# Relative terms as one-pass products, output layers over two blocks of rows, and a new set-up and order

**Trace summary.** One profiled execution on the slowest core, in us unless ns is written; L12 is line 12 of the kernel. 1 busy time (PEld: TensorE's weight loads), 2 busy tenths in 40 slices (PEclk: granted clock), 3 DMA queues, 4 the chain that ended last, 5 costly groups with the idle time before them and its releaser, 6 DMA issues.

```text
span 900.5 us, 15570 instructions
## 1 busy us (share of the span) xinstructions
PE 775.0 (86%) x5670; PEld 677.1 (75%) x5670; DVE 457.3 (51%) x1114; ACT 334.8 (37%) x724; POOL 135.1 (15%) x241
## 2 busy tenths in 40 slices
PE   5359989989988998998899899886868899999990
PEld 3347867877877886887688688675757899999990
DVE  3172465675765767356576756655354422222223
ACT  5103134443442442334145244233336344444430
POOL 5000000001201111020112102102121321212210
PEclk9965789998997997589699799869989799999996
DMA  7890762102102111010211120073832111111116
GB/s 223 215 223 10 168 160 80 38 18 75 55 23 70 46 37 56 25 52 20 72 46 36 36 75 25 28 211 98 256 80 83 55 41 41 46 41 40 42 36 218
DMA packets 56032, 72.16 MB, mean 80 GB/s; under 512 B 6371, under 2 KB 45119, under 8 KB 55703
## 3 DMA queue, kind: packets, MB, share of 16 engines
q1 hardware_dynamic: 52550, 64.17, 26.2%
q0 software_dynamic: 3408, 7.02, 2.3%
HBM read 27.26 MB, written 23.17 MB: 56 GB/s over the span
## 4 chain that ended last, share of the span: by engine, by line
PE 72%; DVE 16%; issue 3%; SPq 2%; DMA 2%; ACT 2%; POOL 2%; DVEq 0%; ACTq 0%; POOLq 0%
PE ps L2070 8%; PE ps L1727 7%; PE ps L1728 6%; PE ps L1769 6%; PE ps L2053 6%; PE ps L2054 6%; PE ps L1912 3%; PE ps L1813 3%; PE ps L1885 3%; DVE max_rows_a L1212 3%; PE ps L1851 3%; PE ps L1936 3%; PE ps L1837 3%; DVE den L1232 3%; PE ps L1732 2%
## 5 line engine op out<-in xcount | busy, mean ns | idle before, releaser
L2053 PE MATMUL ps<-rows_t,w_tile 97*128 97x128 f32 x468 | 91.1, 276 | 2.1 <-DVE rows_t L1442 2.1
L2054 PE MATMUL ps<-rows_t,w_tile 96*128 96x128 f32 x468 | 90.5, 274 | 0.0
L2070 PE MATMUL ps<-w_exp,hid_t 128*128 x468 | 85.0, 333 | 1.9 <-DVE y_out L1450 1.4
L1274 DVE TENSOR_REDUCE max_b<-ps 128x3 f32<-128x384 f32 x96 | 48.9, 550 | 68.7 <-PE ps L1953 67.4
L1769 PE MATMUL ps<-s_q,rel_w 128*128 128x96 f32 x512 | 80.3, 319 | 2.1 <-DMA s_q<-staged_a 1.1
L1433 DVE COPY w_tile<-w_exp 96x768 f32 x39 | 21.7, 556 | 114.6 <-PE ps L2054 112.9
L2070 PEld LDWEIGHTS ps<-w_exp,hid_t 128*128 128x128 f32 x468 | 76.9, 194 | 3.4 <-issue 3.3
L1769 PEld LDWEIGHTS ps<-s_q,rel_w 128*128 128x128 f32 x512 | 73.8, 207 | 3.1 <-DMA s_q<-staged_a 1.7
L839 ACT ACTIVATE probs_a<-ps 98x392 f32<-98x392 f32 x96 | 47.9, 499 | 75.2 <-PE ps L1840 72.9
L2053 PEld LDWEIGHTS ps<-rows_t,w_tile 97*128 97x128 f32 x468 | 72.9, 191 | 3.0 <-DVE rows_t L1442 3.0
L2054 PEld LDWEIGHTS ps<-rows_t,w_tile 96*128 96x128 f32 x468 | 71.0, 191 | 0.0
(11 more groups left out here) (224 smaller groups left out, 1676.0 us busy)
## 6 DMA issues: line engine op xcount, KB each, us to landing
xs_dram<-blank SPq DMA_DIRECT2D x32, 388.0 KB, 8.9
w_exp<-in_e_w SPq DMA_DIRECT2D x16, 576.0 KB
ks_a<-staged_a SPq DMA_DIRECT2D x32, 192.0 KB, 3.4
qs_b<-staged_b SPq DMA_DIRECT2D x32, 192.0 KB, 3.0
ks_b<-staged_b SPq DMA_DIRECT2D x32, 192.0 KB, 3.2
tile_x<-xs_dram SPq DMA_DIRECT2D x39, 97.0 KB, 1.9
w_exp<-y_dram SPq DMA_DIRECT2D x8, 384.0 KB, 5.8
rel_w<-in_rel_tables SPq DMA_DIRECT2D x1, 1792.0 KB, 9.6
```

Of the source, the lines that this page charges most:

```text
L1274: ins = dv.tensor_reduce(max_b3[:, h, :], BANK_C[:, h % 3, 0:384].rearrange("p (a k) -> p a k", a=3), AX.X, ALU.max, negate=True).then_inc ...
L2053: pe.matmul(dst, w1_tile[t % 2][:, 0, cols], rows_t[t % 2][:, 0, :], start=True, stop=False)
L2054: ins = pe.matmul(dst, w1_tile[t % 2][0:DC, 1, cols], rows_t[t % 2][0:DC, 1, :], start=False, stop=True)
L2070: ins = pe.matmul(TILE_Y[:, 0:D], hid_t[t % 2][:, f, :], w_exp[:, bass.ds(e, 1), 2 * MLP + f * D:2 * MLP + (f + 1) * D].rearrange("p e d - ...
```

**Timings so far.**

- median of the runs: 903.49 us
- span of the profiled execution: 900.5 us
- TensorE busy: 775.0 us (86%)
- VectorE busy: 457.3 us (51%)
- ScalarE busy: 334.8 us (37%)
- GpSimd busy: 135.1 us (15%)
- TensorE share of the chain that ended last: 72%
- VectorE share of that chain: 16%
- idle time of L1813, of it on maxima (DVE max_rows_a): 19.0 us, 12.3 us
- granted clock, 0 to 60 us, 60 to 100, 180 to 260, 700 to 800: 0.94, 0.50, 0.94, 0.96

**Computes.**

```python
# layer A: windows of 14x14 of the padded 28x28 image, 12 heads of 16
qkv = win.reshape(Bn, N, D) @ qkv_w + qkv_b
attn = einsum('bqc,bkc->bqk', q * scale, k)
Rh, Rw = rel_pos_h[coords], rel_pos_w[coords]
rel_h = einsum('bhwc,hkc->bhwk', r_q, Rh)
rel_w = einsum('bhwc,wkc->bhwk', r_q, Rw)
attn = softmax(attn + rel_h[..., None] + rel_w[..., None, :])
x = shortcut + (attn @ v) @ proj_w + proj_b
x = x + gelu(norm(x) @ fc1_w + fc1_b) @ fc2_w + fc2_b
# layer B: 8 sequences of 256 tokens, causal, 12 heads of 16
t = t + attention(norm(t)) @ lin_w.T + lin_b
# experts: softmax gate, top 2 of 8, gates renormalised
t = t + sum_e combine[:, e] * (gelu(norm(t) @ w1[e] + b1[e]) @ w2[e] + b2[e])
```

**Patch.** The relative tables and queries become one-pass (F32R) operands: queries and tables are each split in a high and a low part and stacked on 128 partitions (high and low queries twice), so that one product of 128 rows gives the sum. The tables are loaded compactly, and split on ScalarE and VectorE in the first step. The normalisation of layer A works on transposed blocks, as that of layer B did, with a reciprocal of the 8 row sums; the results of three groups are packed in two blocks of rows, so that the output layers of A and B have two products for each half of the tokens in place of three. To get the tokens in image order, the value products of layer A write their results in place, the 60 outer positions in two pieces (28 and 32). Constant rows of keys and queries are brought by DMA, not copied by ScalarE and VectorE; the padding keys are computed in place and not by way of a scratch tensor. The blank fill of xs_dram is replaced by one blank tile early and eight indirect scatters behind each expert's last row at the end of routing. Buffers of layer A are released by earlier semaphores, the normalisation is cut in two (statistics, application), and the pieces of a, b, c, d are issued in another order on every engine; for the tiles the order is the same from about the fifth on. The core of the diff:

```diff
-PAIRS, GROUPS = HEADS // 2, HEADS // 4
+PAIRS, GROUPS, PACKS = HEADS // 2, HEADS // 4, 2
...
-            rel_w = sb("rel_w", [P, 2 * WS, P])
+            rel_w = sb("rel_w", [P, 2 * WS, P], F32R)
...
-            s_q = sb("s_q", [P, PAIRS, TOK])
+            staged_a = sb("staged_a", [DC, 8, TOK])
+            s_q = sb("s_q", [P, PAIRS, TOK], F32R)
...
+        def table_blocks(s, rows):
+
+            h, w = slice(s + REL, s + REL + WS), slice(s + REL + WS, s + REL + 2 * WS)
+            return tuple((slice(to, to + n), cols, raw[rows, at:at + n, cols]) for to, n, cols, raw, at in (
+                (0, WS, h, rel_raw, 0), (WS, 24 - WS, w, rel_raw, WS), (24, 2 * WS - 24, w, rel_rest, 0)))
 
...
+        def each_slot(dst, src, n):
+
+            return tuple((dst[r + REL:r + SLOT, :, :].bitcast(F32), src[0:SLOT - REL, 0:n].unsqueeze(1).to_broadcast(
+                [SLOT - REL, HEADS, n])) for r in (0, SLOT))
...
+        def by_packs(dst, src):
+
+            first = [(r, 0, r, r // SLOT) for r in range(0, P, REL)]
+            second = [(r + HD, 0, r, 2 * (r < SLOT)) for r in range(0, P, REL)]
+            third = [(0, 1, 0, 1), (REL, 1, REL, 1), (SLOT, 1, SLOT, 2), (SLOT + REL, 1, SLOT + REL, 2)]
+            return [(dst[r:r + HD, pack], src[at:at + HD, g]) for r, pack, at, g in first + second + third] + [
+                (dst[r + HD:r + REL, 1], src[r + HD:r + REL, 0]) for r in range(0, P, REL)]
...
             def queries_in_a(i):
-                sp.wait_ge(qh_a, i + 1)
-                if i == 0:
-                    sp.wait_ge(rel_in, REL_IN)
-                for e in range(2):
-                    sp.dma_start(s_q[SLOT * e:SLOT * e + HD, :, :], staged_a[:, e, :]).then_inc(q_in_a, 16)
+                for part, ready, staged in ((0, qh_a, 0), (1, ql_a, 6)):
+                    sp.wait_ge(ready, i + 1)
+                    for e in range(2):
+                        for twice in range(2):
+                            first = SLOT * e + REL * twice + HD * part
+                            sp.dma_start(s_q[first:first + HD, :, :].bitcast(F32), staged_a[:, staged + e, :]
+                                         ).then_inc(q_in_a, 16)
 
             def keys_in_a(i):
                 if i:
-                    sp.wait_ge(av_a, GROUPS * i)
+                    sp.wait_ge(sc_a, HEADS * i)
                 for ready, part in ((kh_a, 0), (kl_a, 1)):
                     sp.wait_ge(ready, i + 1)
                     for r in (0, SLOT):
...
+            def blank_ends(i):
+                gp.wait_ge(blanks_at, 1)
+                for e in range(NE):
+                    gp.indirect_dma_start(
+                        out=xs_dram, out_offset=bass.IndirectOffsetOnAxis(ap=blank_at[:, e:e + 1], axis=0),
+                        in_=blank[:, :], in_offset=None).then_inc(blanked, 16)
...
+            def tables_high(i):
 
                 if i == 0:
-                    ac.wait_ge(rows_in, 16)
-                    ac.copy(ks_a[REL:SLOT, :, :], key_rows(REL, KEYS))
-                    ac.copy(ks_b[REL:SLOT, :, :], key_rows(REL, TOK))
+                    ac.wait_ge(rel_in, REL_IN)
+                    ac.wait_ge(tables_clear, 1)
+                    for s in (0, SLOT):
+                        rows = slice(s, s + REL)
+                        for to, cols, raw in table_blocks(s, rows):
+                            ac.activation(rel_w[rows, to, cols], raw, ACT.Copy)
+                        ac.activation(rel_w[rows, 0:WS, s:s + REL], rel_raw[rows, 0:WS, s:s + REL], ACT.Copy
+                                      ).then_inc(rel_set, 1)
+
...
+            def tables_low(i):
+
+                if i == 0:
+                    dv.wait_ge(rel_in, REL_IN)
+                    dv.wait_ge(tables_clear, 1)
+                    for s in (0, SLOT):
+                        rows = slice(s + REL, s + SLOT)
+                        for to, cols, raw in table_blocks(s, rows):
+                            ins = dv.tensor_copy(rel_tmp[rows, to].bitcast(F32R), raw)
+                        after(ins)
+                        for to, cols, raw in table_blocks(s, rows):
+                            ins = dv.tensor_tensor(rel_w[rows, to, cols], raw, rel_tmp[rows, to], ALU.subtract)
+                        ins.then_inc(rel_set, 1)
...
 
                 def go(i):
                     done = GROUPS * i + g + 1
-                    src = BANK_Z[:, 0:TOK]
+                    blocks, packed = (t[:, :].rearrange("p (t c) -> p t c", c=32) for t in (o_heads_a, pack_a))
                     dv.wait_ge(av_a, done)
                     if done > 1:
-                        dv.wait_ge(ot_a, done - 1)
+                        dv.wait_ge(ml_a, done - 1)
+                    if i and g == 0:
+                        dv.wait_ge(ot_a, PACKS * i)
                     hold(dv)
-                    dv.stream_shuffle(den[:, :], src, [HD] * 32).then_inc(dn_a, 1)
+                    dv.transpose(o_heads_a[:, :], BANK_Z[:, 0:TOK]).then_inc(dn_a, 1)
                     dv.wait_ge(dn_a, done)
-                    dv.reciprocal(den[:, :], den[:, :]).then_inc(rc_a, 1)
+                    dv.reciprocal(sums_a[:, :], blocks[:, :, HD]).then_inc(rc_a, 1)
                     dv.wait_ge(rc_a, done)
-                    for dst, val, d in zip(window_pieces(yx(o_a[:, g:g + 1, :])), win_order(src.unsqueeze(1)),
-                                           win_order(den[:, :].unsqueeze(1))):
-                        ins = dv.tensor_tensor(dst[:, 0], val[:, 0], d[:, 0], ALU.mult)
-                    ins.then_inc(ot_a, 1)
+                    n = HD + g // 2
+                    dst = blocks[:, :, 0:n] if g == 2 else packed[:, :, g * HD:g * HD + HD]
+                    dv.tensor_tensor(dst, blocks[:, :, 0:n], sums_a[:, :].unsqueeze(2).to_broadcast([P, TOK // 32, n]),
+                                     ALU.mult).then_inc(ml_a, 1)
+                    if g:
+                        dv.wait_ge(ml_a, done)
+                        dv.transpose(o_a[:, g - 1, :], (pack_a if g == 1 else o_heads_a)[:, :]).then_inc(ot_a, 1)
...
             def values_a(g):
 
+                whole = yx(BANK_Z[:, 0:TOK].unsqueeze(1))[:, 0]
                 for k in range(2):
                     for slot in range(4 * g, 4 * g + 4):
                         h = head_of(slot)
                         r = 32 * (h % 4)
-                        pe.matmul(BANK_Z[r:r + 32, 0:WIN], v_a[0:HALF, k, h, :],
+                        pe.matmul(whole[r:r + 32, 0:WS, 0:WS], v_a[0:HALF, k, h, :],
                                   probs_a[0:HALF, slot // 2 % 3, slot % 2, k * WIN:(k + 1) * WIN],
                                   start=(k == 0), stop=(k == 1))
-                for k in range(2):
-                    for slot in range(4 * g, 4 * g + 4):
-                        h = head_of(slot)
-                        r = 32 * (h % 4)
-                        ins = pe.matmul(BANK_Z[r:r + 32, WIN:TOK], v_a[:, 2 + k, h, :],
-                                        probs_a[:, slot // 2 % 3, slot % 2, 2 * WIN + k * OUT:2 * WIN + (k + 1) * OUT],
-                                        start=(k == 0), stop=(k == 1))
+                for piece, at, n in ((whole[:, 0:WS, WS:S], 0, EDGE), (whole[:, WS:S, :], EDGE, OUT - EDGE)):
+                    for k in range(2):
+                        first = 2 * WIN + k * OUT + at
+                        for slot in range(4 * g, 4 * g + 4):
+                            h = head_of(slot)
+                            r = 32 * (h % 4)
+                            ins = pe.matmul(piece[r:r + 32], v_a[:, 2 + k, h, :],
+                                            probs_a[:, slot // 2 % 3, slot % 2, first:first + n],
+                                            start=(k == 0), stop=(k == 1))
                 ins.then_inc(av_a, 1)
...
             def output(bank, o, w, done, first, last):
 
                 for t in range(2):
-                    for g in range(GROUPS):
+                    for g in range(PACKS):
                         if t == 0:
                             pe.wait_ge(done, first + g + 1)
                         ins = pe.matmul(bank[:, t * D:(t + 1) * D], o[:, g, t * P:(t + 1) * P], w[:, g, :],
-                                        start=(g == 0), stop=(g == GROUPS - 1))
+                                        start=(g == 0), stop=(g == PACKS - 1))
                 ins.then_inc(last, 1)
 
             def output_a(i):
                 if i == 0:
                     pe.wait_ge(mlp_in, MLP_IN)
...
+        row_loads = ((qs_a[MAXROW + 1:SLOT, :, :].bitcast(F32), slot_rows[0:SLOT - MAXROW - 1, KEYS:KEYS + TOK].unsqueeze(
+                          1).to_broadcast([SLOT - MAXROW - 1, HEADS, TOK])),
+                     *each_slot(ks_a, slot_rows, KEYS), *each_slot(ks_b, slot_rows, TOK))
```

The order on TensorE, for example, in the second half of a step:

```diff
+                for i in b:
+                    output_a(i)
                 for i in a:
                     rel_rows(0)(i)
                     rel_rows(1)(i)
```

(173 more changed lines are left out.)

968 lines of the change are left out of this document (313 added, 655 removed).

**After the run.** New time over old: 0.906, so faster.

The kernel after took 816.26 us (median of four runs, 810.66 to 831.82), the kernel before 899.65 us beside it; the ratio is 0.906 with a 95% interval of 0.897 to 0.914. The prediction was 834 us, 806 to 864. Steps are called undisturbed where they are the shortest of their trace and at its highest granted clocks.

What follows compares the result with a forecast made beforehand. The prediction took TensorE to bound the kernel where the change acts, busy 775 of 900.5 us. Its sum was 903.5 - 50 - 12 - 8 - 6 + 7 = 834 us, 8 in 10 between 806 and 864.

Steps and rivals of the forecast that it cites:

- The one-pass products: Relative terms on TensorE: 32 products an image fall from 9.5 to 3.2 us, saving 50 us over eight images.
- The new order: Order of pieces in the steps: "part more may come from the new order", with no size in the sum.
- The output layers over two blocks: Output products of each layer: 12 records become 8 at 0.2 us each, saving 12 us in all.
- The reciprocal: Just before the output products: 1.76 us over 256 columns becomes one over row sums, recovering 8 us.
- The value products: First layer's value products: a third set of records costs at most 1 us an image, 7 us taken in all.
- The set-up: Loads and start: key-row copies and zero fill go, tables are cleared and split first; net gain 6 us.
- The blank rows: Scattered late, at the tiles: 8 transfers should hide behind the early tiles, with no cost in the sum.
- The way to the other side: Steps expose VectorE, clock halves in more stretches, set-up grows 15 us: about 910 us; slower given 0.015.

**Why the prediction was right, and where it was wrong.**

The time (816 us; 834 predicted) was inside the range, but for a reason that the sum did not give. The prediction added up cheaper products (50 us), cheaper output layers (12), a shorter reciprocal (8) and a better set-up (6), less 7 us for more value products; of the new order it said that "part more may come" and left it at zero. That is the step that failed. The main cause of the measured outcome is the new order of the pieces on the engines: with it alone put back, the kernel took 905.5 us in place of 816.3, and a step 68.0 to 69.8 us in place of 59.3. The one-pass products bring their full price only with it. Steps of the traces show this, in us (a step from the middle of the trace, in brackets the shortest of the second to the sixth):

| relative products, rest of the kernel | old order | new order |
|---|---|---|
| full float32 | 72.0 (72.0; the kernel before) | 64.7 (64.5; with the rest of the change) |
| one-pass, nothing else changed | 70.1 (70.0) | |
| one-pass, with the rest of the change | 69.8 (68.0) | 59.3 (59.3; the kernel after) |

That the sum came within 18 us is partly luck. In the two traces the time to the first mark grew by 1.3 us, the seven steps fell by 87.0 and the rest grew by 15.2: a gain that the sum left out was set off by losses that it took for gains or for nothing.

- **The one-pass products, 50 us predicted.** The price on TensorE was nearly right: an image's 32 products go from 9.5 to 3.7 us (0.115 us each, 0.1 estimated), 5.8 us less where the sum had 6.3. With the new order, putting them back to full float32 costs 5.4 us a step, and that kernel took 856.8 us in place of 816.3 (ratios to the kernel before 0.963 and 0.906, by which the two are some 50 us apart). In the kernel before, made alone, they bring 1.9 us a step: over seven steps TensorE is busy 18.3 us less and idle 16.3 us more, since it then waits for the transfer of layer B's maxima and for the normalisation, which the long products had covered. The Trainium skill's page "FP8 and Floating Point Precision", section "TensorE Precision Notes", says that true float32 takes four passes. The trace here shows 9.5 against 3.7 us, a factor of 2.6 in time and not four; no run shows why.
- **The new order, nothing predicted.** With every other part of the change in place and only the old order put back, the kernel took 1.4% more than the kernel before (interval 0 to 2.7%). Of the 10.5 us that the compared step grew by, 5.9 are TensorE's idle time and 4.6 are busy time at a lower granted clock (0.90 in place of 0.97); over seven steps it is 25.7 us idle and 48.3 us busy, at a granted clock of 0.84 in place of 0.92. In the old order TensorE waits 9.3 us for the transfer of layer B's maxima, 9.5 us for its normalised results and 8.5 us for its normalised input; in the new order 0, 0 and 1.7 us. The new order sets other work of TensorE between these pieces and what they wait for. How much each move in it brings was not tried, and neither was the new order alone in the kernel before. Pieces that the old lists did not have were placed by hand in that kernel. Of its loss against the kernel after some 22 us, in the profiled execution, are one step at a granted clock of 0.71; the kernel before has such a step too (85.5 us at 0.76), so single steps and not the run give the size.
- **The output layers over two blocks, 12 us predicted.** Four records fewer in each layer, at 0.16 us (eight in 1.30 us), are 1.3 us an image, 10 us on TensorE. The 0.2 us a record of the prediction held the pipeline's end.
- **The reciprocal, 8 us predicted.** With the reciprocal cut to 8 columns in the kernel before, VectorE did 4.6 us less in a step, and steps at the same granted clock fell by 0.6 us (at 0.93) to 1.7 us (at 0.91); the run took 883.4 us (ratio 0.988, 0.978 to 0.999). The old order bears the size out; in the new one it was not measured.
- **The value products, 7 us of cost predicted.** The added records cost 0.08 us a group, 0.24 us an image, 2 us in all: 28 and 32 columns cost together little more than 60.
- **The set-up, 6 us of gain predicted.** It was a loss: the first relative product started at 51.3 us in place of 37.7. The cause is the form of the table loads, four transfers whose outer dimension is a repetition of 4. The share of the DMA engines was 0.38 during the wait, and what was queued behind them was late, the 0.8 KB of padding keys among it. With the same bytes in transfers of 16 partitions the share was 1.06, the start 31.6 us and the run 793.1 us (ratio 0.889 against 0.906). The Trainium skill's page "DMA: Bandwidth & Descriptors", section "Rules for kernel authors", says that an outermost dimension of fewer than 16, as a leading broadcast of c copies, confines a DMA to at most c engines; the trace agrees: from 10 to 31 us the share was 0.28 with the repetition of 4 and 1.07 without.
- **The blank rows, predicted to hide.** They did not: TensorE waited 7.7 us for rows of a tile while eight scatters of some 1.3 us each held GpSimd ahead of the finished tiles. Spread over eight tiles the wait fell to 1.1 us, but the run did not become measurably shorter (0.906): up to the ninth tile TensorE was idle 6.2 us less and busy 3.6 us more, at a granted clock of 0.78 in place of 0.82. The stretch from the last feed-forward product to the ninth tile is also where the end of the run lost its 15 us: 104.7 us in place of 90.2, of it 7.8 us idle and 6.7 us busy at a granted clock of 0.82 in place of 0.89. Why the clock is lower there no run shows.
- **The way to the other side, 910 us**, named a mechanism that is real: shorter products expose waits for VectorE, and the clock falls. It is what happened when the order was put back, 905.5 us, with the first relative product 13 us later than in the kernel before (50.9 against 37.7). In the kernel after that product is late too (51.3 us), and it escapes the rest by its order.

**What to carry to other kernels.**

A product that is made cheaper is worth its time only where something else stands ready to cover the waits that it covered: look in the chain at what comes just behind it, a transfer, a normalisation, and forecast the order together with the price, as one term. When a change is a new order of issue, read in a step how much of it is idle time and how much is time at a low granted clock, and take that sum as the most that it can bring, not zero (here 6.1 us idle and a clock of 0.93 over 72.0 us, by estimate 5 us more). Write a load so that its outermost dimension is 16, as the run here did, and not a repetition of 4; one slow load delays what is queued behind it. When a wait has been taken away and the time stays, look at the busy time and the granted clock of that stretch.

**What the runs showed of the hardware.**

- The same records of TensorE (3637 and 3636 in seven steps) took 397.2 us of busy time at a mean granted clock of 0.92 and 445.5 us at 0.84; only the order of issue differs between the two kernels.
- In the kernel before, taking 4.6 us a step off VectorE made a step 0.6 us shorter at the same granted clock of 0.93.
- A reciprocal over 128x256 float32 took 1.75 us, one over 128x8 took 0.20 us.
- While a broadcast load of 1.8 MB by four transfers with an outer dimension of 4 was under way, the DMA engines moved 86 GB/s at a share of 0.38 (10 to 51 us); with 16 transfers of 16 partitions it was 151 GB/s at a share of 1.06 (15 to 31.5 us). The last load of 0.8 KB behind it landed after 15.1 and 9.0 us.
- Twice as many value records with half the columns each (28 and 32 in place of 60) took 0.41 us in place of 0.33.
